# Slot rows of the following expert: turned by DMA instead of by TensorE, made by VectorE in the middle of the hidden layer

**Trace summary.** One profiled execution on the slowest core, in us unless ns is written; L12 is line 12 of the kernel. 1 busy time (PEld: TensorE's weight loads), 2 busy tenths in 40 slices (PEclk: granted clock), 3 DMA queues, 4 the chain that ended last, 5 costly groups with the idle time before them and its releaser, 6 DMA issues.

```text
span 748.7 us, 15276 instructions
## 1 busy us (share of the span) xinstructions
PE 706.1 (94%) x5773; PEld 542.1 (72%) x5773; DVE 515.2 (69%) x1154; ACT 375.3 (50%) x583; POOL 305.2 (41%) x264
## 2 busy tenths in 40 slices
PE   6859999999999998999999999976999999999995
PEld 3336887887887883787778777844778778878874
DVE  7665677686686654568777876565677766766862
ACT  2516356357347434455565556430744653663560
POOL 5244467567566521011011100034065765765642
PEclk9958999999999999999999999987999999999998
DMA  9919943433331008021022101112315124322000
GB/s 302 263 34 365 301 125 97 146 114 98 121 105 34 30 29 280 29 86 58 29 86 84 56 28 58 58 56 65 135 61 165 57 92 142 98 92 91 8 2 1
DMA packets 52128, 76.46 MB, mean 102 GB/s; under 512 B 6174, under 2 KB 44388, under 8 KB 51752
## 3 DMA queue, kind: packets, MB, share of 16 engines
q1 hardware_dynamic: 44392, 62.25, 25.6%
q0 software_dynamic: 7680, 13.46, 5.7%
HBM read 60.16 MB, written 27.33 MB: 117 GB/s over the span
## 4 chain that ended last, share of the span: by engine, by line
PE 80%; DVE 9%; issue 3%; ACT 3%; DMA 2%; POOL 1%; POOLq 0%; SPq 0%; DVEq 0%; ACTq 0%
PE ps L1032 28%; PE ps L1043 19%; PE ps L862 15%; PE ps L1048 9%; PE ps L1013 2%; PE ps L1126 2%; PE ps L892 1%; PE ps L883 1%; DMA xe<-tok,slot_id 1%; DVE r_st L1360 1%; ACT r_xn_both L736 1%; PE ps L1155 1%; DVE rows L1694 1%; DVE a_st L1596 1%; DVE rows_first L1681 1%
## 5 line engine op out<-in xcount | busy, mean ns | idle before, releaser
L1530 DVE TENSOR_TENSOR arena<-r_xn_both,arena 128x640 f16<-128x640 f32 x128 | 120.0, 940 | 81.0 <-ACT r_xn_both L771 80.8
L771 ACT ACTIVATE arena<-ps,b_cols 128x640 f16<-128x640 f32 x128 | 101.7, 795 | 76.3 <-PE ps L1032 45.6
L601 POOL DMA_INDIRECT xe<-tok,slot_id x80 | 102.6, 1283 | 52.4 <-issue 52.4
L1032 PE MATMUL ps<-xT_hi,w_hi 128*128 128x320 f16 x512 | 111.4, 299 | 0.1
L1032 PE MATMUL ps<-xT_hi,w_lo 128*128 128x320 f16 x512 | 111.3, 299 | 0.0
L1032 PE MATMUL ps<-xT_lo,w_hi 128*128 128x320 f16 x512 | 111.3, 299 | 0.0
L771 ACT ACTIVATE r_xn_both<-ps,b_cols 128x640 f32<-128x640 f32 x128 | 101.0, 789 | 0.0
L610 POOL TENSOR_SCALAR w_hi<-w_sb 128x1024 f16<-128x1024 f32 x32 | 89.2, 2818 | 0.3
L758 ACT CAST xT_hi<-ps 128x512 f16<-128x512 f32 (+1 forms) x48 | 23.1, 517 | 131.5 <-PE ps L1013 131.5
L1043 PE MATMUL ps<-w_hi,arena 128*128 128x256 f16 x640 | 80.4, 273 | 0.1
L1048 PE MATMUL ps<-w_hi,arena 128*128 128x256 f16 x640 | 80.3, 273 | 0.0
(11 more groups left out here) (223 smaller groups left out, 1282.6 us busy)
## 6 DMA issues: line engine op xcount, KB each, us to landing
w_sb<-in_L_ffn_w_dram SPq DMA_DIRECT2D x32, 1024.0 KB, 6.0
tok<-rows_first SPq DMA_DIRECT2D x2, 2064.0 KB, 11.9
tok<-rows SPq DMA_DIRECT2D x8, 516.0 KB, 3.4
rows_first<-in_L_attn_x_dram SPq DMA_DIRECT2D x8, 512.0 KB, 8.1
out_dram<-rows SPq DMA_DIRECT2D x8, 512.0 KB, 3.0
x<-x_rows SPq DMA_DIRECT2D x7, 512.0 KB, 3.9
b_sb<-in_L_ffn_b_dram SPq DMA_DIRECT2D x2, 1024.0 KB, 6.5
xe<-tok,slot_id POOLq DMA_INDIRECT x80, 4.7
```

The costliest lines, as they stand in the source:

```text
L601: pool.indirect_dma_start(xe[n % 2][:, s, :], None, tok[ph], bass.IndirectOffsetOnAxis(ap=slot_id[:, e * NS + s:e * NS + s + 1], axis=0), ...
L771: nc.scalar.activation(dst.rearrange("p (a t) -> p a t", a=2), ps[:, b:b + 2, 0:HALF], ACT.Relu, scale=H_SCALE / W_SCALE, bias=b1_cols[:, ...
L1032: mm = nc.tensor.matmul(ps[:, b + a, 0:HALF], w_part[:, k, m * P:(m + 1) * P], x_part[:, k, a * HALF:(a + 1) * HALF], start=(k == 0 and i ...
L1530: nc.vector.tensor_tensor(hT_lo[:, m, :], h_full[:, m % 2, :], hT_hi[:, m, :], ALU.subtract).then_inc(s_hlo, 1)
```

**Timings so far.**

| what | us |
|---|---|
| median of 3 runs | 751.26 |
| the profiled execution: its own time | 750.4 |
| the profiled execution: its span | 748.7 |
| TensorE busy (PE) | 706.1 (94%) |
| VectorE busy (DVE) | 515.2 (69%) |
| ScalarE busy (ACT) | 375.3 (50%) |
| GpSimd busy (POOL) | 305.2 (41%) |
| 594 to 630 us: PE, DVE, ACT, POOL busy | 36.00, 27.19, 16.60, 20.85 |
| one gather (POOL L601), mean | 1.283 |
| one half of w2 split by VectorE (L1516), mean in 594 to 632 us | 1.218 |
| one transpose pair out of PSUM by ScalarE (L758), mean in 594 to 632 us | 0.517 |

**Reference program.**

```python
def _L0_ffn_ref(x, wg, w1, b1, w2, b2):          # 8 experts, d_model 256, hidden 1024
    tokens = x.reshape(-1, d_model)
    capacity = int(1.25 * T / num_experts)        # 640 slots an expert
    combine, dispatch = _top1_gate(tokens, wg, capacity)
    dispatched = jnp.einsum('sec,sm->ecm', dispatch, tokens)
    h = jax.nn.relu(jnp.einsum('ecm,emf->ecf', dispatched, w1) + b1[:, None, :])
    expert_out = jnp.einsum('ecf,efm->ecm', h, w2) + b2[:, None, :]
    return jnp.einsum('sec,ecm->sm', combine, expert_out).reshape(x.shape)

x = x + 0.5 * _L0_ffn_ref(_layernorm(x), wg, w1, b1, w2, b2)
x = x + _L0_attn_ref(_layernorm(x), Wq, bq, Wk, bk, Wv, bv, Wo, bo, R)
x = x + 0.5 * _L0_ffn_ref(_layernorm(x), wg, w1, b1, w2, b2)
```

**Change tried.** For every expert but the first of a mixture, VectorE computes each slot tile twice (`xs` in float, `xs_hi` in half precision) and subtracts them into `xs_lo` (`slot_halves`), during the hidden layer of the expert before and right after it; ten DMA transposes an expert on the sync engine's queue (`slots_turn`) write `xT_hi` and `xT_lo`, of which there are now two each. The transposes by TensorE, the copies by ScalarE and the subtraction from PSUM remain for the first expert only. VectorE splits w2 one and two blocks later and w1 one and two slots later; GpSimd issues its gathers ahead of splitting w2; TensorE waits for w2 by halves. The loads of w1 and w2 stand behind the transposes in the queue. Some semaphores are merged. The new buffers lie in memory that the attention stage uses.

```diff
@@ -166,8 +166,15 @@
         wg_in = y_b[:, :, :].rearrange("p j d -> p (j d)")[:, 0:KD * (NBAT - 1) * E].rearrange(
             "p (k c) -> p k c", k=KD)
         f_experts = [r_xn_both[0:NBAT // 2 * E, g * SEQ:(g + 1) * SEQ] for g in range(2)]
-        a_xT_hi = sb("a_xT_hi", [P, KD, SEQ], F16)
-        a_xT_lo = sb("a_xT_lo", [P, KD, SEQ], F16)
+        a_xT_both = sb("a_xT_both", [P, 2, KD, SEQ], F16)
+        a_xT_hi, a_xT_lo = (a_xT_both[:, i, :, :] for i in range(2))
+        xs_hi = r_xn_both[:, 2 * CAP:2 * CAP + NS * D // 2].bitcast(F16).rearrange("p (s d) -> p s d", s=NS)
+        xs_lo = a_xT_both[:, :, :, :].rearrange("p i k t -> p (i k t)")[:, 0:NS * D].rearrange(
+            "p (s d) -> p s d", s=NS)
+        xT_hi.append(a_xn[:, :, :].rearrange("p j d -> p (j d)").bitcast(F16)[:, 0:KD * CAP].rearrange(
+            "p (k t) -> p k t", k=KD))
+        xT_lo.append(r_xT_both[:, :, :, :].rearrange("p i k t -> p (i k t)")[:, 0:KD * CAP].rearrange(
+            "p (k t) -> p k t", k=KD))
 
 
         assert FM * CAP >= (2 * KD + 3 * KD) * SEQ
...
@@ -453,6 +462,25 @@
                 sp.dma_start(tok[0][i * half * SEQ:(i + 1) * half * SEQ, :].rearrange("(b j p) d -> p (b j) d", j=NJ, p=P),
                              rows_first[:, i * half:(i + 1) * half, :, :].rearrange("p b j d -> p (b j) d")
                              ).then_inc(s_tok_first, 16)
+
+            def slots_turn(n):
+                sp.wait_ge(s_h, FM * (n - 1))
+                if n == 1:
+                    sp.wait_ge(s_gate_hot, 2)
+                for s in range(NS):
+                    for i, (x_rows_part, x_T_part) in enumerate(((xs_hi, xT_hi), (xs_lo, xT_lo))):
+                        sp.wait_ge(s_rows, 2 * (NS * turned(n) + s) + i + 1)
+                        sp.dma_start(x_T_part[n % 2][:, :, s * P:(s + 1) * P], x_rows_part[:, s, :],
+                                     transpose=True).then_inc(s_xT, 16)
+
+            def expert_traffic(n):
+                e = n % E
+                if e + 1 < E:
+                    slots_turn(n + 1)
+                if e + 2 < E:
+                    load_w2(n + 2, (n + 2) // 2, n + 2)
+                if e + 3 < E:
+                    load_w1(n + 3, (n + 3) // 2, n + 3)
 
             load_rows(0)
             load_rows(1)
...
@@ -620,13 +652,13 @@
                                             bass.IndirectOffsetOnAxis(ap=slot_id[:, e * NS + s:e * NS + s + 1], axis=0),
                                             y_rows[n % 2][:, s, :], None, bounds_check=T - 1,
                                             oob_is_err=False).then_inc(s_yscat[n % 2], 16)
-                if e != E - 1:
-                    w2_high(n + 1)
                 if e + 2 < E:
                     for s in range(NS):
                         gather(n + 2, s)
-
-            pool.wait_ge(s_xe_zero, 2)
+                if e != E - 1:
+                    w2_high(n + 1)
+
+            pool.wait_ge(s_zero, 3)
             pool.wait_ge(s_tok_first, 32)
             pool.wait_ge(s_slot_id, 1)
             for n in range(2):
@@ -656,13 +688,13 @@
 
             norm_rstd(0, 0, 0)
             steps(pool, 0, 3, NBAT - 1, NBAT + 2, attend)
-            w2_high(E)
             for q in s_tok:
                 pool.wait_ge(q, 16 * NBAT // 2)
             pool.wait_ge(s_slot_id, 2)
             for n in (E, E + 1):
                 for s in range(NS):
                     gather(n, s)
+            w2_high(E)
             for q in s_keep:
                 pool.wait_ge(q, 16 * NBAT // 2)
             for n in range(E, 2 * E):
...
@@ -777,7 +809,6 @@
                 relu(n, h, r)
                 if r % E != E - 1:
                     w1_high(n + 1, h if r % 2 == 0 else h + 1, r + 1)
-                    slots_T(n + 1, h, r + 1)
 
             slots_T(0, 0, 0)
             steps(act, 0, 2, E - 2, E, expert)
...
@@ -1016,7 +1045,10 @@
 
 
             def hidden(n, h, r):
-                pe.wait_ge(s_xlo, 3 * n + 3)
+                if r % E == 0:
+                    pe.wait_ge(s_xlo, 3 * (r // E) + 3)
+                else:
+                    pe.wait_ge(s_xT, 32 * NS * (n - r // E))
                 pe.wait_ge(s_w1lo, KD * (n + 1))
                 for m in range(FM):
 
@@ -1025,7 +1057,7 @@
                     elif m < 2 and r >= 1:
                         pe.wait_ge(s_hf, FM * n + m - 1)
                     b = H_BANKS[m % 3]
-                    parts = [(w1_hi, xT_hi), (w1_hi, xT_lo), (w1_lo, xT_hi)]
+                    parts = [(w1_hi, xT_hi[r % 2]), (w1_hi, xT_lo[r % 2]), (w1_lo, xT_hi[r % 2])]
                     for k in range(KD):
                         for i, (w_part, x_part) in enumerate(parts):
                             for a in range(2):
@@ -1040,6 +1072,11 @@
 
                 def high_part(s, w_part, first, last):
                     for m in range(first, last):
+                        if s == 0 and m == FM // 2:
+                            if w_part is w2_hi:
+                                pe.wait_ge(s_w2hi, 2 * (n + 1))
+                            else:
+                                pe.wait_ge(s_w2lo, 2 * (n + 1))
                         nc.tensor.matmul(ps[:, bank(s), 0:D], hT_hi[:, m, s * P:(s + 1) * P], w_part[:, m, :],
                                          start=(m == 0 and w_part is w2_hi), stop=False)
 
@@ -1049,7 +1086,7 @@
                                               start=False, stop=(m == FM - 1))
                     mm.then_inc(s_y, 1)
 
-                pe.wait_ge(s_w2hi, 2 * (n + 1))
+                pe.wait_ge(s_w2hi, 2 * n + 1)
                 pe.wait_ge(s_hhi, FM * (n + 1) - 1)
                 if r >= 1:
                     pe.wait_ge(s_yb, NS * n)
@@ -1060,7 +1097,7 @@
                 pe.wait_ge(s_hhi, FM * (n + 1))
                 for s in range(2):
                     high_part(s, w2_hi, FM - 1, FM)
-                pe.wait_ge(s_w2lo, 2 * (n + 1))
+                pe.wait_ge(s_w2lo, 2 * n + 1)
                 for s in range(2):
                     high_part(s, w2_lo, 0, FM)
                 pe.wait_ge(s_hlo, FM * (n + 1))
@@ -1068,10 +1105,6 @@
                     low_part(s)
                 for s in range(2, NS):
                     pe.wait_ge(s_yb, NS * n + s - 1)
-                    if s == NS - 2 and r % E != E - 1:
-                        slots_T(n + 1, h, r + 1, 0, 1)
-                    elif s == NS - 1 and r % E != E - 1:
-                        slots_T(n + 1, h, r + 1, 1, (NS + 1) // 2)
                     for w_part in (w2_hi, w2_lo):
                         high_part(s, w_part, 0, FM)
                     low_part(s)
...
@@ -1504,11 +1537,30 @@
                 at = xe[r % 2]
                 lo, hi = SLOT_PIECES[i]
                 if r >= 1 and i == 0:
-                    dve.wait_ge(s_xtp, 3 * n)
+                    dve.wait_ge(s_rows, 2 * NS * (n - 1 - r // E))
                 dve.wait_ge(s_xe[i][r % 2], 16 * (hi - lo) * (h + 1))
                 for s in range(lo, hi):
                     nc.vector.tensor_scalar(xs[:, s, :], at[:, s, 0:D], at[:, s, RSTD:RSTD + 1],
                                             at[:, s, SHIFT:SHIFT + 1], ALU.mult, ALU.add).then_inc(s_xs, 1)
+
+            def slot_halves(n, h, r, s):
+                at = xe[r % 2]
+                piece = 0 if s < SLOT_PIECES[0][1] else 1
+                lo, hi = SLOT_PIECES[piece]
+                made = NS * (n - 1 - r // E) + s
+                if s == 0:
+                    dve.wait_ge(s_xtp, 3 * (r // E + 1))
+                    dve.wait_ge(s_xT, 32 * NS * (n - 1 - r // E))
+                if s == lo:
+                    dve.wait_ge(s_xe[piece][r % 2], 16 * (hi - lo) * (h + 1))
+                nc.vector.tensor_scalar(xs[:, s, :], at[:, s, 0:D], at[:, s, RSTD:RSTD + 1],
+                                        at[:, s, SHIFT:SHIFT + 1], ALU.mult, ALU.add).then_inc(s_xs, 1)
+                nc.vector.tensor_scalar(xs_hi[:, s, :], at[:, s, 0:D], at[:, s, RSTD:RSTD + 1],
+                                        at[:, s, SHIFT:SHIFT + 1], ALU.mult, ALU.add).then_inc(s_rows, 1)
+                dve.wait_ge(s_xs, NS * n + s + 1)
+                dve.wait_ge(s_rows, 2 * made + 1)
+                nc.vector.tensor_tensor(xs_lo[:, s, :], xs[:, s, :], xs_hi[:, s, :],
+                                        ALU.subtract).then_inc(s_rows, 1)
 
             def w2_low(n, h, r, i):
                 at = slice(i * FM // 2, (i + 1) * FM // 2)
...
@@ -1550,27 +1602,28 @@
 
             def expert(n, h, r):
                 hn = h if r % 2 == 0 else h + 1
+                more = r % E != E - 1
                 for m in range(FM):
                     h_low(n, h, r, m)
-                    if m in (FM // 2 - 1, FM // 2 + 1):
-                        w2_low(n, h, r, (m - FM // 2 + 1) // 2)
-                more = r % E != E - 1
+                    if m in (FM // 2 + 1, FM // 2 + 2):
+                        w2_low(n, h, r, m - FM // 2 - 1)
```

(72 more changed lines are left out.)

**Outcome.** The kernel now needs 8.1% more time.

| | before | after |
|---|---|---|
| median, us | 750.52 (749.74 to 751.68, 4 runs) | 811.33 (810.13 to 813.13, 4 runs) |
| ratio | | 1.0808, 95% interval 1.0789 to 1.0827 |
| span of the profiled execution, us | 748.7 | 808.4 |

A forecast was written before the change was run, and what follows sets the result against it. The prediction took TensorE as the limit, with ReLU and TensorE held by VectorE's wait for rows and added pass; twelve experts at 3.9 us more gave +47, taken as +41 for shorter landings: 792 us, range 764 to 815.

The forecast's parts named there:

- TensorE is the limit and the transposes are worth 1.4 us an expert: TensorE, busy 36.00 of 36.00 us, loses ten float transposes per following expert: 1.4 us each, 14 times, 20 us in all.
- Gathers start 3.1 us after the last expert's end: On GpSimd, gathers wait for the last scatter, ending at 2.9 us, and start at about 3.1, ahead of w2's 5.55 us split.
- The second gather starts at 4.7 and lands 4.6 us later, at 9.3: In the hidden layer, VectorE finishes its second low half at 5.7 us, then idles 3.6 us for gathered rows landing at 9.3.
- 13.6 us of work before the first product: VectorE's queue from 9.3 to 22.9 us: six low halves, two halves of w2 and five slots of three operations.
- First product taken at 22.9, expert about 31 us: TensorE, ready for the third slot at 17.9 us, starts it at 23.5 and needs 7.7 more: 3.9 us more per expert.
- Twelve experts, +47 us, taken down to +41 for shorter landings: Six experts of each stage wait, twelve in all, adding 47 us; row landings nearer the shortest, 2.9 us, make it +41.
- The transposes by DMA should hide: DMA transposes have some 8 us between the last row half and the next expert, so they should cost no time.
- The other side: 731 us if rows are there and VectorE's passes overlap: Strongest opposite case: TensorE stays full and 14 x 1.4 us come off, giving 731 us; faster was given chance 0.13.

**Why the prediction was right, and in which terms it was off.**

The prediction said 792 us, 764 to 815, slower with a chance of 0.83. Measured were 811.3 us against 750.5, a ratio of 1.081.

The main cause of the measured loss: VectorE executes in order, and the change put the five slots' three operations (6.2 us) and, ahead of them, a wait for rows that GpSimd cannot fetch before the last expert is finished, between the low halves of the hidden layer and the first product (the output of an expert's first slot, which VectorE takes out of PSUM). The change also moved GpSimd's split of w2 beside that queue, and the two stretch it by 2.9 us. TensorE stands still for 4.4 us an expert behind it: 3.2 for ReLU values, whose buffers VectorE frees late, and 1.2 for a low half of w2. Each ordinary inner expert (experts 1 to 6 of a mixture are inner ones, timed from the end of the expert before) then takes 31.3 us in place of 27.25. With the gathers left out it took 27.2 us (kernel 771.8), with one operation a slot in place of three 28.3 (779.0), with both 26.4 (754.1), with GpSimd's split of w2 left out 28.3 (770.9); with 50 of the 70 pairs of DMA transposes left out nothing changed (812.4). The savings of the single runs overlap, since all these causes stand in one queue.

Point by point:

- **TensorE is the limit and the transposes are worth 1.4 us an expert.** Right that it is the limit, the size too large: an expert without transposes took 26.1 us before and an expert with them 27.25, so 1.1 us.
- **Gathers start 3.1 us after the last expert's end, even though they now go ahead of the split of w2.** Right: 681.57 - 678.36 = 3.2 us.
- **The second gather starts at 4.7 and lands 4.6 us later, at 9.3; VectorE is idle for 3.6 us.** Mis-sized. It started at 4.6 and VectorE went on 2.9 us later, at 7.5, idle for 1.8. The median landing was taken from a mixed stretch; 2.9 was its shortest value.
- **13.6 us of work before the first product.** Mis-sized the other way: 15.3 us. The work itself is 12.3 us, as the kernel with GpSimd's old order shows (833.9 us); the prediction's 13.6 adds up mean durations, and many operations start 0.1 us before the one ahead has ended. The other 2.9 us are VectorE operations that are stretched while GpSimd splits w2. The change moved that split from 2.9 us to 9.7 us after the start of the hidden layer, into VectorE's densest stretch. With the split left out an inner expert took 28.3 us and the kernel 770.9.
- **First product taken at 22.9, expert about 31 us.** 22.7 and 31.3: the two errors cancelled, which is luck. The prediction let TensorE wait for the third slot, whose PSUM the first product leaves. It waited earlier, for ReLU values and for w2's low half, and then reached the third slot just as the first product was out (701.57 against 701.51).
- **Twelve experts, +47 us, taken down to +41 for shorter landings.** The step that failed. The reduction answered to a landing that was indeed shorter, but the 31 us held through the collision. Seven experts came out at 31.1 to 31.6. Four took 32.3 to 33.9, 6.5 us more in all, for two reasons that the prediction had no term for. In two of them (32.3 and 33.9) the rows came 1.0 us later. In three (32.8, 32.9 and 33.9) TensorE's clock fell right behind its waits, where the kernel before had full speed in every inner expert: sixteen output products took 2.8 us in place of 1.9, and the expert 1.5 us more. By these differences the clock cost about 4.6 us and the late rows 2.0, an estimate. In four other inner experts the clock fell too, but the slower products took the place of waits that would have come (0.6 to 0.8 us for w2's low half in place of 1.2). With the gathers or the split left out the clock stayed at full speed in every inner expert but the first of the first mixture. And expert 1 of the first mixture took 37.1, 5.8 more than the ordinary ones.
- **The transposes by DMA should hide.** Right for eleven of twelve: the last one is issued 5 us before the next expert starts. Wrong for expert 1 of the first mixture, whose ten transposes stand in the sync engine's queue behind set-up loads and then take 1.24 us or more each to issue; TensorE stood still for 8.7 us.
- **The other side: 731 us if rows are there and VectorE's passes overlap.** Too hopeful. With the gathers left out and the pass cut to a third the kernel took 754.1 us, against 750.1 before on the same chip: 0.8 us gained on an inner expert, and more than that lost at expert 1.

The sum as measured: 12 x (31.3 - 27.25) = 48.6 us, 5.8 for expert 1, 6.5 for the four slow ones, less 1.1 for the rest: 59.8, where the spans differ by 59.7.

What stays open: why the rows of two experts come 1.0 us late, what expert 1 of the first mixture takes when its transposes do not stand behind the loads (no run tried it), and how the 4.0 us that came off with the gathers divide exactly, as leaving them out also moved the split of w2.

**What to carry to other kernels.**

When work is moved off the busiest engine, lay out the queue of the engine that receives it, in order, from the moment its input can exist: a pass that depends on the previous stage's last result is late in the middle of the next one, and every buffered neighbour inherits the wait. Count a wait for data and the work behind it as one queue; removing either alone gives back more than half of it here, so neither run alone tells the shares. Look also at what a reordering pushes beside what: a GpSimd operation over SBUF moved by 7 us cost 2.9 us an expert, against the 1.8 us of wait that was left, and the reordering still paid, as it had made the wait 5.5 us shorter.

**What the runs showed of the hardware.**

A DMA transpose of 128 x 256 half-precision values takes 1.17 to 1.26 us to issue on the sync engine's queue (128 of 140; the others up to 2.5), so the ten of an expert take 12.5 us of that queue, but no time of others that these runs could find, apart from the late ones of expert 1. The Trainium skill, page "Advanced Engine Details and Errata", section "X-Bar Transpose (TRN2)", calls such transfers as fast as regular ones; here the issue is the larger cost: 1.2 us for a transpose of 64 KB, where a load of 1 MB of weights takes 0.37 to 0.59 us to issue in the inner experts.

TensorE's granted clock fell where it had been held. In the expert of 33.9 us, after (us, busy us and count by engine, PEclk, DMA share, GB/s):

```profile
core 0: us, PE busy (x) PEld busy (x) DVE busy (x) ACT busy (x) POOL busy (x), PEclk, DMA share, GB/s
658.10:661.50 3.40, 1.14 (x10) 0.71 (x9) 3.37 (x4) 2.96 (x4) 2.70 (x1) 1.00 0.17 35
661.50:664.90 3.40, 1.90 (x16) 1.19 (x14) 3.40 (x5) 2.25 (x3) 0.00 (x0) 1.00 0.20 41
664.90:668.30 3.40, 2.77 (x15) 2.02 (x16) 3.33 (x8) 1.12 (x2) 0.00 (x0) 0.66 0.06 13
668.30:671.70 3.40, 3.40 (x28) 2.70 (x26) 1.70 (x5) 0.00 (x0) 0.00 (x0) 0.84 0.22 45
```

TensorE is busy for 1.14 and 1.90 of 3.40 us, and in the next two stretches it has the lower level (1.2 in place of 2.4 GHz) for a part of the time. The waits alone did not decide it. Whole experts in the same columns, after: one of 32.8 us, and the ordinary one of 31.3 us with 4.4 us of waits:

```profile
580.59:613.37 32.78, 28.31 (x218) 21.64 (x217) 23.59 (x37) 13.71 (x18) 16.94 (x13) 0.95 0.42 126
678.36:709.64 31.28, 26.84 (x218) 20.71 (x217) 23.49 (x38) 13.71 (x18) 17.81 (x13) 1.00 0.33 95
```

The first had nearly the same waits (2.2, 1.0 and 1.2 us against 2.3, 0.9 and 1.2), and its rows came as early (7.4 us against 7.5 after the start), but its clock fell right behind the waits. It fell in eight of the twelve inner experts after and in none before. With GpSimd's order of before, whose wait is the longest, the mean clock of the whole span was 0.925, against 0.954 after and 0.972 before.
